# Query 1/rms as the scale of the masked minimum, a three-pass float32r output projection, and a new instruction order in an 8-core attention and feed-forward block

## What was changed

1. From unit 2 on the rotation takes the unscaled query (two instructions on 512 columns), and 1/rms becomes the scale operand of the masked minimum. The factor has one row per token and one column per head, whereas a score row is a pair of head and token. So SyncE writes it to DRAM and reads it back in the other layout with four loads of single elements.
2. Wo and the attention output are split into high and low float32r parts: Wo by ScalarE (high) and GpSimd (low), the output by ScalarE and VectorE. `out_proj` has three float32r passes where it had one float32 product.
3. The order of instructions is changed on every engine, and two pairs of the feed-forward's parts change places.

```diff
+            def spread_scales(u):                                  # SyncE
+                if not RT <= u < NU:
+                    return
+                k = u % NS
+                sp.wait_ge(q_pow, u + 1)
+                if u >= RT + NS:
+                    sp.wait_ge(q_spread[k], 64 * ((u - RT) // NS))
+                sp.dma_start(rstd_bounce[k], q_rstd[:, k]).then_inc(q_bounced[k], 16)
+                sp.wait_ge(q_bounced[k], 16 * ((u - RT) // NS + 1))
+                if u >= NS:
+                    sp.wait_ge(min_done[1], u - NS + 1)
+                for h in range(HU):
+                    rows = rstd_bounce[k].rearrange("(i r) h -> h r i", r=G)[h]
+                    sp.dma_start(q_scale[h * G:(h + 1) * G, k], rows, allow_slow_non_contiguous=True).then_inc(q_spread[k], 16)
...
+                    dve.tensor_tensor(a, bank, c, ALU.mult)        # q_rotate, u >= 2
+                    dve.tensor_tensor(b, bank[:, :, ::-1], s, ALU.mult).then_inc(q_rope, 1)
+                    return
...
+                scale = 1.0                                        # masked_min
+                if n >= RT:
+                    dve.wait_ge(q_spread[n % NS], 64 * ((n - RT) // NS + 1))
+                    scale = q_scale[:, n % NS, i:i + 1]
                 dve.tensor_tensor_reduce(probs[:, r, cols(n, i)], bank_s[i % 2][:, part_of_bank(n, i)], maskf[:, S - w:S],
-                                         scale=1.0, scalar=NO_MIN, op0=ALU.add, op1=ALU.min,
+                                         scale=scale, scalar=NO_MIN, op0=ALU.add, op1=ALU.min,
...
-                    mm = pe.matmul(bank_y[:, c * C:(c + 1) * C], oT[:, n % 2, h], wo_sb[:, k % 2, h],
...
+                    pe.matmul(y, oT_hi[:, n % 2, h], wo_hi[:, k % 2, h], start=first, stop=False, skip_group_check=True)
+                    pe.matmul(y, oT_hi[:, n % 2, h], wo_lo[:, k % 2, h], start=False, stop=False, skip_group_check=True)
+                    mm = pe.matmul(y, oT_lo[:, n % 2, h], wo_hi[:, k % 2, h], start=False, stop=last, skip_group_check=True)
...
+            def oT_low(n):                                         # VectorE
+                dve.wait_ge(oT_hi_done, n + 1)
...
+                dve.tensor_tensor(dst, src, hi.bitcast(F32), ALU.subtract).then_inc(oT_lo_done, 1)
...
+            def wo_high(k, part):                                  # ScalarE, two heads at a time
+                act.activation(wo_hi[:, k % 2, h], wo_raw[:, k % 2, h], ACT.Copy).then_inc(wo_hi_done, 1)
...
+            def wo_low(k, part):                                   # GpSimd, two heads at a time
+                pool.tensor_tensor(wo_lo[:, k % 2, h], wo_raw[:, k % 2, h], wo_hi[:, k % 2, h].bitcast(F32),
+                                  ALU.subtract).then_inc(wo_lo_done, 1)
...
             def body(t):                                           # TensorE
                 scores(t + 1, 3)
-                transposes(t, 0)
                 scores(t + 1, 2)
                 scores(t + 1, 0)
+                transposes(t, 0)
                 transposes(t, 1)
+                q_transposes(t + 2)
                 weighted_values(t - 1)
-                q_transposes(t + 2)
...
             def body(t):                                           # VectorE
+                masked_min(t + 1, 3)
                 q_mean_square(t + 3)
-                masked_min(t + 1, 3)
+                masked_min(t + 1, 2)
                 q_rotate(t + 3)
-                masked_min(t + 1, 2)
+                masked_min(t + 1, 0)
                 q_low(t + 2)
-                masked_min(t + 1, 0)
```

More of the change, by code:

```diff
@@ L63, in build @@
     NG = FC // 2
+    NS = 4
     assert P_ == P and D == P and NWF == 12 and C == 256 and NB == 4 and KV == 4 and R == 8 * G and RT == 2 and CC == 2 and F == 1024 and NP == 16
@@ L73, in build @@
     wf_at = {i + 1: i for i in range(NWF)}
-    middle = {4: ("T", 2), 8: ("T", 3), 9: ("U", 0), 10: ("U", 1), 11: ("G", 2), 12: ("U", 3), 15: ("D", 0)}
-    end = {9: ("G", 0), 10: ("G", 1), 11: ("U", 2), 12: ("G", 3)}
+    middle = {4: ("T", 2), 8: ("T", 3), 9: ("U", 0), 10: ("U", 1), 11: ("U", 2), 12: ("G", 3), 15: ("D", 0)}
+    end = {9: ("G", 0), 10: ("G", 1), 11: ("G", 2), 12: ("U", 3)}
     keys_at = {1: 2, 5: 3}
@@ L111, in build @@
         wq_lo = sb("wq_lo", [P, 2, CC, W4], F32R)
-        wo_sb = sb("wo_sb", [P, 2, WOC, C])
+        wo_raw = sb("wo_raw", [P, 2, WOC, C])
+        wo_hi = sb("wo_hi", [P, 2, WOC, C], F32R)
+        wo_lo = sb("wo_lo", [P, 2, WOC, C], F32R)
         wf_raw = sb("wf_raw", [P, WFR, 512])
@@ L130, in build @@
         pT = sb("pT", [P, 2, 15, P])
-        oT = sb("oT", [P, 2, HU, P])
+        oT_hi = sb("oT_hi", [P, 2, HU, P], F32R)
+        oT_lo = sb("oT_lo", [P, 2, HU, P], F32R)
         given = sb("given", [P, 9 * D + G2])
@@ L150, in build @@
         q_meansq = sb("q_meansq", [P, 2, HU])
-        q_rstd = sb("q_rstd", [P, 2, HU])
+        q_rstd = sb("q_rstd", [P, NS, HU])
+        q_scale = sb("q_scale", [P, NS, NB])
         exp_bias = sb("exp_bias", [P, 2, NB])
@@ L158, in build @@
         k_square = sb("k_square", [P, NB, D], BF16)
-        k_row = sb("k_row", [P, 3, NB, D])
         k_a = sb("k_a", [P, NB, D])
@@ L168, in build @@
             x_sb = sb_early("x_sb", [P, NB, C])
+            k_row = sb_early("k_row", [P, 3, NB, D])
         gate_t = sb("gate_t", [P, 2, 512])
@@ L281, in wf_target @@
             return wl8[:, (i - 8) * 2:(i - 8) * 2 + 2].rearrange("p k n -> p (k n)")
+        rstd_bounce = nc.dram_tensor("rstd_bounce", (NS, P, HU), F32).ap()
         block = ctx.enter_context(nc.Block())
@@ L295, in load_wo @@
                 if k >= 2:
-                    sp.wait_ge(wo_done, WOC // 2 * (k - 1))
-                sp.dma_start(wo_sb[:, k % 2], wo[:, k * WOC:(k + 1) * WOC]).then_inc(wo_in[k % 2], 16)
+                    sp.wait_ge(wo_lo_done, RT * (k - 1))
+                sp.dma_start(wo_raw[:, k % 2], wo[:, k * WOC:(k + 1) * WOC]).then_inc(wo_in[k % 2], 16)
             def load_wf(i):
@@ L316, in _ @@
             sp.dma_start(wk_sb[:, 1:KV], wk[:, 1:KV]).then_inc(wk_in[1], 16)
+            load_wf(0)
             load_wq(1)
-            load_wf(0)
             load_wq(2)
@@ L323, in _ @@
             load_wq(3)
-            load_wf(3)
             load_wo(1)
             load_own()
+            load_wf(3)
+            spread_scales(2)
+            spread_scales(3)
             for t in range(NP):
@@ L334, in _ @@
                     load_wo((t + 1) // 2)
+                spread_scales(t + 4)
             for c in range(RT):
@@ L497, in weighted_values @@
                 if n > 0:
-                    pe.wait_ge(oT_done, n)
+                    pe.wait_ge(oT_lo_done, n)
                 else:
@@ L511, in out_proj @@
                 k, c = n // RT, n % RT
-                pe.wait_ge(wo_in[k % 2], 16 * (k // 2 + 1))
-                pe.wait_ge(oT_done, n + 1)
+                pe.wait_ge(wo_hi_done, RT * (k + 1))
+                pe.wait_ge(wo_lo_done, RT * (k + 1))
+                pe.wait_ge(oT_hi_done, n + 1)
+                pe.wait_ge(oT_lo_done, n + 1)
                 if n == 0:
@@ L519, in out_proj @@
                 for h in range(HU):
-                    mm = pe.matmul(bank_y[:, c * C:(c + 1) * C], oT[:, n % 2, h], wo_sb[:, k % 2, h],
-                                   start=(n == 0 and h == 0), stop=(n >= NP - RT and h == HU - 1), skip_group_check=True)
+                    y, first, last = bank_y[:, c * C:(c + 1) * C], n == 0 and h == 0, n >= NP - RT and h == HU - 1
+                    pe.matmul(y, oT_hi[:, n % 2, h], wo_hi[:, k % 2, h], start=first, stop=False, skip_group_check=True)
+                    pe.matmul(y, oT_hi[:, n % 2, h], wo_lo[:, k % 2, h], start=False, stop=False, skip_group_check=True)
+                    mm = pe.matmul(y, oT_lo[:, n % 2, h], wo_hi[:, k % 2, h], start=False, stop=last, skip_group_check=True)
                 mm.then_inc(wo_done, 1)
@@ L579, in _ @@
             scores(0, 3)
+            v_proj(2)
             scores(0, 2)
             scores(0, 0)
-            v_proj(2)
             q_transposes(1)
+            scores(0, 1)
             q_proj(2)
-            scores(0, 1)
-            k_proj(2)
             scores(1, 3)
@@ L590, in _ @@
             q_proj(3)
+            k_proj(2)
             k_transposes(1)
@@ L594, in _ @@
             transposes(0, 0)
+            k_proj(3)
             q_transposes(2)
-            k_proj(3)
             transposes(0, 1)
@@ L617, in late_body @@
                 scores(t + 1, 3)
+                scores(t + 1, 2)
                 transposes(t, 0)
-                scores(t + 1, 2)
+                transposes(t, 1)
                 scores(t + 1, 0)
-                transposes(t, 1)
+                q_transposes(t + 2)
+                transposes(t, 2)
+                part(middle.get(t))
                 weighted_values(t - 1)
-                q_transposes(t + 2)
+                part(end.get(t))
```

(158 more changed lines are left out.)

6 lines of the change are left out of this document (3 added, 3 removed).

## What the kernel has to compute

```python
xn = layernorm(x)                                    # x: (4, 512, 256) float32
q = rms_norm(xn @ Wq, q_norm_w)                      # 32 heads of 128, per head
k = rms_norm(xn @ Wk, k_norm_w); v = xn @ Wv         # 4 key/value heads
q, k = rope(q, k)
attn = softmax(causal(q @ k.T * 128 ** -0.5)) @ v    # float32
ffn = qdot(gelu(qdot(xn, Wg0)) * qdot(xn, Wg1), Wl)  # operands rounded to float8 e4m3
out = x + attn.reshape(2048 // 4, -1) @ Wo + ffn     # per batch; Wo: 4096 x 256
```

## Where the time went without the edit

| | before |
|---|---|
| device time, median of 3 runs | 201.32 us (201.15 to 202.56) |
| the profiled execution: its time, and the span of its slowest core | 202.7 us, 200.9 us |
| TensorE matmul / weight load busy | 175.7 us (87%) / 138.9 us (69%) |
| VectorE, ScalarE, GpSimd busy | 138.6 (69%), 124.6 (62%), 121.9 us (61%) |
| chain of waits, by engine | DVE 28%, PE 23%, POOL 22%, issue 12%, ACT 11%, DMA 3% |

### Profiler output for the unedited kernel

The page is one execution under the profiler, slowest core; times in us unless marked ns, Lnnn a source line. Parts: engine busy times, 40 slices in busy tenths (PEclk is TensorE's granted clock), DMA queues, the critical chain, the costliest instruction groups (busy, mean ns, idle before and its releaser), DMA issues.

```text
span 200.9 us, 3514 instructions; the slowest of 8 cores (195.9 to 200.9 us)
## 1 busy us (share of the span) xinstructions
PE 175.7 (87%) x961; PEld 138.9 (69%) x961; DVE 138.6 (69%) x460; ACT 124.6 (62%) x438; POOL 121.9 (61%) x142
## 2 busy tenths in 40 slices
PE   7399699499989989999989899989998939987993
PEld 2195698399767767888866688767776818765862
DVE  1646877846848985968598867848469899495502
ACT  2036658479696577689774759777767582828320
POOL 1302664777786799697877978776858668170000
PEclk9859999979999999999999999999999996999999
DMA  5990847002000404050404041040003000030001
GB/s 110 268 297 24 287 118 228 0 18 90 0 0 0 151 14 150 7 160 0 157 7 153 3 157 49 4 130 32 2 0 108 0 0 0 2 103 2 3 0 52
DMA packets 5810, 14.47 MB, mean 72 GB/s; under 512 B 672, under 2 KB 1568, under 8 KB 5792
## 3 DMA queue, kind: packets, MB, share of 16 engines
q1 hardware_dynamic: 5504, 13.86, 22.6%
q10 hardware_dynamic: 288, 0.39, 0.6%
HBM read 13.99 MB, written 0.26 MB: 71 GB/s over the span
## 4 chain that ended last, share of the span: by engine, by line
DVE 28%; PE 23%; POOL 22%; issue 12%; ACT 11%; DMA 3%; DVEq 0%; ACTq 0%; POOLq 0%
POOL probs L1220 9%; POOL q_rstd L1207 6%; PE bank_o L505 5%; DVE rope_b L740 5%; ACT probs L1031 5%; DVE rope_a L739 4%; DVE probs L779 4%; POOL wf_raw L1224 4%; DMA x_sb<-in_x 3%; PE bank_t L381 3%; PE bank_t L488 3%; PE bank_y L520 2%; DVE k_b L713 2%; DVE k_a L712 2%; POOL k_rstd L1194 1%
## 5 line engine op out<-in xcount | busy, mean ns | idle before, releaser
L1031 ACT ACTIVATE probs<-probs,exp_bias 128x448 f32<-128x448 f32 (+3 forms) x64 | 34.2, 536 | 35.1 <-DVE exp_bias L779 35.0
L1220 POOL TENSOR_SCALAR probs<-probs,inv_sum 128x448 f32<-128x448 f32 (+7 forms) x60 | 37.9, 643 | 18.2 <-DVE inv_sum L791 18.2
L505 PE MATMUL bank_o<-pT,v_sb 128*128 128x512 f32 (+3 forms) x128 | 37.2, 434 | 1.1 <-ACT pT L1043 1.1
L505 PEld LDWEIGHTS bank_o<-pT,v_sb 128*128 128x128 f32 x128 | 23.1, 190 | 14.2 <-issue 9.2
L520 PE MATMUL bank_y<-wo_sb,oT 128*128 128x256 f32 x128 | 30.3, 380 | 0.6 <-DVE y_sb L850 0.6
L1213 POOL TENSOR_TENSOR rope_a<-rope_a,rope_b 128x512 f32<-128x512 f32 x15 | 19.3, 1284 | 15.9 <-DVE rope_b L740 15.9
L739 DVE SCALAR_TENSOR_TENSOR rope_a<-bank_q,q_rstd,cq 128x128 f32<-128x128 f32 x56 | 19.3, 344 | 13.9 <-POOL q_rstd L1207 13.9
L779 DVE CUSTOM_DVE_ANT_0 probs<-bank_s,maskf 128x448 f32<-128x448 f32 (+3 forms) x64 | 28.3, 449 | 0.8 <-PE bank_s L347 0.8
L1043 ACT ACTIVATE pT<-bank_t 128x512 f32<-128x512 f32 (+1 forms) x48 | 24.8, 519 | 2.6 <-PE bank_t L488 2.6
L488 PE MATMUL bank_t<-given,probs 128*128 128x128 f32 x160 | 25.5, 276 | 0.0
L520 PEld LDWEIGHTS bank_y<-wo_sb,oT 128*128 128x128 f32 x128 | 23.1, 190 | 3.4 <-issue 1.0
(11 more groups left out here) (129 smaller groups left out, 362.5 us busy)
## 6 DMA issues: line engine op xcount, KB each, us to landing
wq_raw<-in_wq SPq DMA_DIRECT2D x8, 512.0 KB, 4.8
wo_sb<-in_wo SPq DMA_DIRECT2D x8, 512.0 KB, 3.9
wf_raw<-in_wf SPq DMA_DIRECT2D x12, 256.0 KB, 3.3
wv_sb<-in_wv SPq DMA_DIRECT2D x1, 512.0 KB, 10.3
given<-in_tables SPq DMA_DIRECT2D x1, 384.0 KB, 7.2
wk_sb<-in_wk SPq DMA_DIRECT2D x1, 384.0 KB, 11.0
x_sb<-in_x ACTq DMA_DIRECT2D x1, 256.0 KB, 5.8
x_sb<-in_x SPq DMA_DIRECT2D x1, 256.0 KB, 5.6
```

Of the source, the lines that this page charges most:

```text
L505: mm = pe.matmul(bank_o[:, j * P:NB * P], v_sb[:, j, g], p_keys(r, j), start=(j == 0), stop=(j == NB - 1))
L1031: act.activation(p, p, ACT.Exp, bias=exp_bias[:, n % 2, column(i)], scale=-1.0, accum_out=row_sum[:, n % 2, column(i)]).then_inc(exp_done[ ...
L1220: pool.tensor_scalar(p, p, inv_sum[:, n % 2, column(i)], 1.0, ALU.mult, ALU.mult).then_inc(probs_ready[i], 1)
```

## Forecast, written ahead of the run

The prediction took the loop to be bound by TensorE's columns, with short waits for the masked minimum. Its sum was 201.3 - 6 (passes) - 1.5 (earlier minima) + 0.7 (end) = 194.5 us, range 190.0 to 199.5.

## Timing with the edit

The kernel now needs 4.5% less time.

The changed kernel takes 192.65 us (median of four, 192.32 to 192.78) against 201.6 us: a ratio of 0.9548, 95% interval 0.9509 to 0.9586, so 4.5% or about 9 us faster. The forecast was 194.5 us. The profiled execution took 192.32 us, its slowest core spanned 190.4 us. Executions in which one die ran at a lower clock, or which lie more than 1.5% above the fastest of their kernel, are left out of the results; that leaves two of five for the changed kernel without its three passes, two of five in the old order and two of four with the short low part of Wo (the profiles of these last two are of executions left out, of 208.64 and 190.24 us), while the scale alone is given over all four of its executions.

The account below looks back on a forecast made before the run.

Parts of the forecast that it names:

- Three passes shorten TensorE's list, 6 us.: Output projection: twelve float32r passes take TensorE about 1.4 us instead of 1.78, saving 6 us over 16 units.
- GpSimd may become the bound and eat the gain, 204 us.: Loop: GpSimd's list delays normalised probabilities, half of 20 us stays on the path; about 204 us; slower by over 1% 0.13.
- The minima come earlier, perhaps 1.5 us.: Masked minimum in the loop: VectorE should be earlier with the minima, giving TensorE perhaps 1.5 us back.
- Two bodies to travel: Trip of 1/rms through DRAM: the factor, no longer awaited by the rotation, has some two bodies of time to travel.
- The end, 0.7 us.: Kernel's end: oT_low stands between last copy and last projection, 0.7 us more, 0.4 back from the shorter projection.

## Looking back

### Why the sum came close though its main term had the wrong sign

Main cause of the measured 9 us: 1/rms left the path from the query projection to the row minima, and the new order used the room. These two without the three passes took 183.0 us, ratio 0.906, about 19 us less than before. The three passes then gave about 9.6 us back, to 192.65 us.

- **"Three passes shorten TensorE's list, 6 us."** This step failed, in sign. The list is shorter, by less than was said: an output projection holds TensorE for 1.52 us instead of 1.73 to 1.78, about 4 us over 16 units instead of 6. But the changed kernel with its float32 projection put back took 183.0 us instead of 192.65. The prediction called the loop TensorE's. It counted the low parts of Wo on GpSimd nearly as they came (20 us and 142 us of busy time; 21.4 and 140.6 in the profile) and wrote that some normalising would be late, but gave that no term in its sum, only a chance to the case in which GpSimd binds. In the changed kernel GpSimd is busy 89.3 of 92 us of the loop, TensorE 87.7; in the kernel with the float32 projection TensorE is busy 89.0 of 89.0 and GpSimd 78.6. The chain of waits in the loop went from TensorE alone in that kernel to 39.6 of 92.6 us on GpSimd, 13.4 on loads of Wo and 14.9 on TensorE, so TensorE's saved columns bought nothing. The passes cost 9 to 12 us in the old order with the scale too, and 16 us in the new order without the scale; alone they were not run. The Trainium skill, "Perfetto Trace Analysis", section "Identifying the Most-Contended Engine", says that occupancy is a fair measure for GpSimd, while TensorE's busy share is not one of how close it is to its peak. The trace agrees on GpSimd in part: at 97% of the loop it holds the largest share of the chain, but not half of it. On TensorE no run here shows it; its busy total in the profiled executions was 169.1 us with the passes and 169.3 without them.
- **"GpSimd may become the bound and eat the gain, 204 us."** The mechanism of this rival happened in part, and it started from a much larger gain. It put 10 us of GpSimd's work on the path. With most of GpSimd's low part of Wo left out, the changed kernel took 187.4 us, some 5 us less.
- **What the rival did not name.** The passes also put Wo's load on ScalarE's path, because ScalarE makes the high part of Wo in its place in an in-order list. It waited for that load 7.2 us on the profiled core of the changed kernel, 1.3 to 11.0 us over the eight cores. SyncE issues the load from a list in which it also waited 45.8 us for the trip of 1/rms through DRAM; and the load waits for its buffer, which GpSimd's low part sets free. The chain shows both: one load of Wo follows the trip of 1/rms, the next one a low part on GpSimd. A third buffer for Wo, beside the shortened low part, ended the wait on every core and took away 2.7 us more.
- **"The minima come earlier, perhaps 1.5 us."** The mechanism was right, the size far too small. The prediction read TensorE's short waits for the minima and not the chain behind them. ScalarE's wait for the minima is the better gauge: 35.1 us before, 8.1 us with scale and order alone, 13.7 us in the changed kernel. In the runs that lack the scale or the order it is 27.1 us (194 to 197 us, the scale alone), 31.2 us (205.7 us, scale and passes), 44.7 us (212.4 us, the order alone) and 53.9 us (228.6 us, order and passes). The scale also halves VectorE's work on the rotation, from 2.74 to 1.36 us a unit, and no run separates that from the wait. But in the new order the scale is worth 29 us (212.4 to 183.0), while VectorE's busy time fell by 10.6 us (137.9 to 127.3), so the shorter work alone is too small.
- **The order.** It had no term in the sum. Alone it made the kernel 11 us slower, because the rotation then stood 28.1 us behind the power on GpSimd. With the scale alone in the old order the kernel took 194 to 197 us. Both together took 183.0 us. Neither is the cause by itself.
- **The trip of 1/rms through DRAM.** "Two bodies to travel" held nearly everywhere: a minimum stood before it once, for 2.3 us.
- **The end, 0.7 us.** The low part stands there as foreseen, with 0.69 us between the last copy and the last projection. What it costs in time was not measured by itself.
- **The sum.** 194.5 us came within 1% by luck: a missed gain of some 17 us and a missed cost of some 15 us nearly cancelled.

### What to carry to other kernels

When two engines of an in-order pipeline are at eight or nine tenths, price each added instruction on every engine against the loop as it will be after the gain, not against the one before. A change of several parts wants its parts undone one at a time: here one part of three cost 9.6 us inside a change that won 9. And a factor that commutes with the work can be applied later than where it is made, which takes a wait off the path, but the order must be made anew around it: here the same order won 11 to 14 us with the late factor and cost 11 us without.

### What was not expected of the hardware

VectorE became slower at some of its work where it overlapped with GpSimd's. The key rotation reads both operands from SBUF. It took 608 ns on average before (50 to 150 us) and 1033 ns after. The low part of the queries, which has one operand in PSUM, took 554 and 557 ns.

```profile
L712 DVE SCALAR_TENSOR_TENSOR k_a<-k_row,k_rstd,ck 128x128 f32<-128x128 f32 x8 | 4.9, 608 | 0.0
```

```profile
65.45 1.29 POOL L1298 TENSOR_TENSOR wo_lo<-wo_raw,wo_hi 128x512 fp32r<-128x512 f32 x1
65.54 1.35 DVE L744 SCALAR_TENSOR_TENSOR k_a<-k_row,k_rstd,ck 128x128 f32<-128x128 f32 x1
```

One by one, those that met no GpSimd instruction took 0.34 us (four of eight before, none after). Those that began less than 0.1 us after a GpSimd instruction with two SBUF operands took 1.24 to 1.38 us and ended 0.14 to 0.15 us after it (two before, five after), as in the second fence. The others met GpSimd's normalising, which has one tensor operand, and took 0.51 to 0.67 us. One in the changed kernel, at 100.94 us, began 0.08 us ahead of such an instruction and took 0.34 us. The Trainium skill, "SBUF — State Buffer", section "SBUF: two separate sides", says that GpSimd and a VectorE instruction with two SBUF inputs, or in a mode that uses both ports, take turns on one shared pair of ports, which is held for a whole instruction. The trace agrees in these instructions. A fuller GpSimd does not by itself mean slower ones: in the changed kernel without the three passes GpSimd was busy 88 of the same 100 us and the mean was 495 ns, without the scale 76 us and 882 ns.

The masked minimum with a scale read per partition costs more than with a constant: 741 against 692 ns on 512 columns, 274 against 214 ns on 64, so 49 to 66 ns at each of the eight widths. The single changes agree: 751 and 275 ns with the scale alone, 691 and 213 ns with the order alone.

The slowest cores are those with the lowest clock of TensorE: in the profiled execution of the changed kernel core 5 spanned 184.1 us at a mean granted clock of 1.000, cores 1 and 6 190.4 us at 0.964 and 0.972. On core 1 TensorE stood idle for 2.48 us up to 155.46 us, behind a copy of the feed-forward's gate; from 150 to 160 us the granted clock was 0.73, and from 156 to 160 us 0.50. Passes on 448 columns then started 0.38 us apart, which is the lower level, 1.2 GHz; near 81 us they start 0.20 us apart. The idle time does not settle it alone: all eight cores have it, and on cores 2, 4 and 5 the clock stayed at 1.00 from 140 to 180 us. The spread of the cores need not be the clock's alone either: cores 1 and 6 also waited longest for the load of Wo, 7.2 and 11.0 us, and the three fastest cores 1.3 to 4.3 us; no run separates the two.

```profile
155.46 1.04 PE L564 MATMUL bank_m<-x,wg 128*128 128x256 fp8e4 x4 [2.48 <-ACT gate_b L1124]
...
156.66 0.57 PE L374 MATMUL bank_s<-kt_lo,q_hi 128*128 128x448 f32 x1
157.04 0.57 PE L375 MATMUL bank_s<-kt_hi,q_lo 128*128 128x448 f32 x1
```
